# Four graph layers in one kernel: folded score terms, roots on ACT, earlier maxima, a diagonal masked in place, and readerless matmuls in two transitions

### What does this kernel compute?

```python
x = _layernorm(x + _L0_gnn_ref(x, adj, ...))   # 4 heads, clipped scores
x = _layernorm(x + _L1_gnn_ref(x, adj, ...))   # 4 heads, masked softmax
x = _layernorm(x + _L2_gnn_ref(x, adj, W, a))
x = _layernorm(x + _L3_gnn_ref(x, adj, W, a))

def _L2_gnn_ref(h, adj, W, a):
    Wh = jnp.einsum('bnf,fo->bno', h, W)
    s_i = Wh @ a[:Fout, 0]
    s_j = Wh @ a[Fout:, 0]
    e = leaky_relu(s_i[:, :, None] + s_j[:, None, :], negative_slope=0.2)
    mask = (adj > 0) | jnp.eye(N, dtype=bool)
    e = jnp.where(mask[None, :, :], e, -jnp.inf)
    return jax.nn.elu(jnp.einsum('bij,bjo->bio', softmax(e), Wh))

def _L3_gnn_ref(x, adj, W, a):          # the same for each of 4 heads,
    ...                                 # without the diagonal added to the mask
    e = jnp.where(adj[None, None] > 0, e, MASK_VAL)   # MASK_VAL = -9e15
    ...
    return jax.nn.elu(h)
```

### What was edited?

- In stages 2 and 3 the query's own term is no longer in the row of each score tile (a constant for each query cancels in the softmax). The row matmul stays and carries the shift alone. The matmuls, ACT copies, DVE subtractions and DMA loads of the high and low parts of that row are gone.
- The inverse root is computed on ACT as Exp(-0.5 Ln(var + eps)) instead of as a power on POOL, apart from three that stay on POOL.
- ELU's Relu on ACT is replaced by a minimum within DVE's addition; the other half of the addition is done before the exponential is needed. The first half's exponential of stage 3 stands before the last tile's.
- Four maxima of the first half of the keys move from the tile loop to before the first shift.
- Stage 2's diagonal is cleared within the mask and put back by POOL afterwards, so that each diagonal tile needs one mask matmul instead of two or three.
- The fallback of stage 3 compares the maxima instead of counting with 16 matmuls, and POOL spreads it.
- Matmuls whose result nobody reads (128x128 by 128x512, bf16) are added: 5, 2 and 8 going into stage 2, and 8, 2 and 8 going into stage 3.
- PE turns back stage 3's accumulators two tiles later, and the head rows' second half follows the first shift.

```diff
+BUSY = (5, 2, 8, None, 8)
+ELU3 = 15
+ROOTS1 = (3, 6)
+
 W3 = D + 1
 ODD = 2 * D
...
@@ -481,21 +476,27 @@
                 pool.tensor_scalar(mask_t[:, j, :], mask_t[:, j, :], 0.0, -BIG, ALU.is_le, ALU.mult).then_inc(s_mask2, 1)
             for j in range(BLOCKS):
                 pool.wait_ge(s_mask2, j + 1)
-                pool.tensor_tensor(diag_t[:, j, :], mask_t[:, j, j * P:(j + 1) * P], anti[:, :], ALU.mult).then_inc(s_diag, 1)
+                pool.tensor_copy(diag_t[:, j, :], mask_t[:, j, j * P:(j + 1) * P]).then_inc(s_diag, 1)
+            for j in range(BLOCKS):
+                pool.wait_ge(s_diag, j + 1)
+                own = mask_t[:, j, j * P:(j + 1) * P]
+                pool.tensor_tensor(own, own, anti[:, :], ALU.mult).then_inc(s_loops, 1)
             power(2, "", 0)
-            power(2, "", 1)
-
             pool.wait_ge(s_s1, UNITS1)
             pool.memset(qs[:, 3, :].bitcast(F32), 0.0).then_inc(s_zero, 1)
+            for j in range(BLOCKS):
+                pool.wait_ge(s_score[2], BLOCKS * (j // IB) + j + 1)
+                pool.tensor_copy(mask_t[:, j, j * P:(j + 1) * P], diag_t[:, j, :]).then_inc(s_unlooped, 1)
+            pool.wait_ge(s_vtot, 1)
             for c in range(2):
-                power(3, "", c)
-            pool.wait_ge(s_spare, 2)
+                pool.wait_ge(s_alone, c + 1)
+                for it in blocks(c):
+                    pool.tensor_scalar(spare[:, it, :], vtot[:, :], alone[:, it:it + 1], None, ALU.mult).then_inc(s_spare, 1)
+            pool.wait_ge(s_spare, BLOCKS)
             for c in range(2):
                 pool.wait_ge(s_half[3], 2 * (H - 2) + c + 1)
                 part = by_half(cs, c)[:, :, 0:F - D]
                 pool.tensor_tensor(part, part, by_half(spare, c)[:, :, 0:F - D], ALU.add).then_inc(s_fallen, 1)
-            for c in range(2):
-                power(4, "", c)
         @block.scalar
         def _(act):
@@ -514,14 +515,6 @@
                 act.activation(head_part(stage, c, name, h)[0:rows, :], ps[0:rows, head_bank(stage, e), :], ACT.Identity,
                                bias=bcol[0:rows, col, h:h + 1]).then_inc(s_head_hi, 1)
-            def rows_high(stage, c):
-
-                act.wait_ge(s_ev["row_ps"], ev("row_ps", stage, c))
-                act.wait_ge(s_sel, 5)
...
@@ -534,15 +527,13 @@
                 r = ps[0:2 * H, bank_of(3, c, "hrow"), :]
                 act.wait_ge(s_ev["hrow_ps"], ev("hrow_ps", 3, c))
-                act.activation(rowp[:, 0, cut(c)].bitcast(F32), r, ACT.Copy)
-                act.activation(rowp[:, 1, cut(c)].bitcast(F32), r, ACT.Copy, scale=1.0 - SLOPE)
-                act.activation(rowp[:, 2, cut(c)], r, ACT.Copy, scale=SLOPE).then_inc(s_ev["hrow"], 1)
+                act.activation(rowp[:, 0, cut(c)], r, ACT.Copy)
+                act.activation(rowp[:, 1, cut(c)], r, ACT.Copy, scale=1.0 - SLOPE).then_inc(s_ev["hrow"], 1)
             def place_shift(layer, c):
                 act.wait_ge(s_place_ps[layer], c + 1)
-                act.activation(rowst[ROW_SHIFT:ROW_SHIFT + 1, cut(c)],
-                               ps[ROW_SHIFT:ROW_SHIFT + 1, bank_of(layer, c, "place"), :], ACT.Copy).then_inc(s_placed[layer], 1)
+                act.activation(rowst[0:1, cut(c)], ps[0:1, bank_of(layer, c, "place"), :], ACT.Copy).then_inc(s_placed[layer], 1)
...
@@ -553,21 +544,29 @@
                     to, got = v3[:, :, c * IB:(c + 1) * IB, 0:D], got.rearrange("p (t h d) -> p h t d", h=H, d=D)
                 act.activation(to, got, ACT.Copy).then_inc(s_ev["v"], 1)
-            def keep_spare(c):
-
-                act.wait_ge(s_spare_ps, c + 1)
-                act.activation(by_half(spare, c), ps[:, 5 - c, :].rearrange("p (t f) -> p t f", f=F), ACT.Copy,
-                               scale=1.0 / NODES).then_inc(s_spare, 1)
+            def keep_vtot():
+
+                act.wait_ge(s_vtot_ps, 1)
+                act.activation(vtot[:, :], ps[:, 5, 0:F], ACT.Copy, scale=1.0 / NODES).then_inc(s_vtot, 1)
             def below_zero(stage, c):
                 act.wait_ge(s_half[stage - 1], 2 * (HEADS[stage - 1] - 1) + c + 1)
                 if stage == 4:
                     act.wait_ge(s_fallen, c + 1)
-                act.activation(by_half(neg, c), by_half(cs, c), ACT.Exp).then_inc(s_ev["ex"], 1)
-                act.wait_ge(s_ev["ex"], ev("ex", stage, c))
-                act.activation(by_half(neg, c), by_half(neg, c), ACT.Relu, scale=-1.0, bias=unit[:, 0:1]
-                               ).then_inc(s_ev["e"], 1)
+                act.activation(by_half(neg, c), by_half(cs, c), ACT.Exp).then_inc(s_ev["e"], 1)
+
+            logs_taken = [0]
+
+            def root(stage, name, c):
+
+                k = 0 if name else 1
+                r = rstd[:, k, c * IB:(c + 1) * IB]
+                act.wait_ge(s_ev["var" + name], ev("var" + name, stage, c))
+                act.activation(r, mv[:, k, c * IB:(c + 1) * IB, 1], ACT.Ln, bias=eps[:, 0:1]).then_inc(s_logs, 1)
+                logs_taken[0] += 1
+                act.wait_ge(s_logs, logs_taken[0])
+                act.activation(r, r, ACT.Exp, scale=-0.5).then_inc(s_ev["rstd" + name], 1)
             act.preload_act_table_set("natural_log_exp_and_others")
...
             for e in range(8):
                 head_high(1, e)
+                if e == ROOTS1[0]:
+                    root(1, "0", 1)
+                if e == ROOTS1[1]:
+                    root(1, "", 1)
             turned(1, 1)
             for e in range(8, 12):
                 head_high(1, e)
@@ -647,7 +651,7 @@
                     act.activation(prob1[:, n % RING1, :], prob1[:, n % RING1, :], ACT.Exp, scale=-1.0,
                                    bias=shmx[:, n % 4:n % 4 + 1], accum_out=den[:, n:n + 1]).then_inc(s_exp1, 1)
...
@@ -683,40 +687,48 @@
                     if by_act(layer, s):
                         act.wait_ge(s_open[layer], bent(layer, s))
                         relu(s)
-                place_shift(layer, 0)
+                    if s == 0:
+                        place_shift(layer, 0)
+                if layer == 3:
+                    heads_rows(1)
                 act.wait_ge(s_open[layer], bent(layer, RING - 1))
                 for s in range(total):
+                    if layer == 2 and s == ELU3:
+                        below_zero(3, 0)
                     exps(s)
                     r = s - 1 + RING
                     if r < total and by_act(layer, r):
                         relu(r)
-                    if s == ROWS_AT:
-                        rows_high(layer, 1)
                     if s == VALUES_AT:
                         keep_values(layer, 1)
                     if s == QUERIES_AT:
                         spread_queries(layer, 1)
                     if s == PLACE_AT:
                         place_shift(layer, 1)
-                    if layer == 3 and s - 1 - FALLBACK_AT in (0, 1):
-                        keep_spare(s - 1 - FALLBACK_AT)
+                    if layer == 3 and s == FALLBACK_AT + 1:
+                        keep_vtot()
             heads(2)
-            below_zero(3, 0)
+            root(3, "", 0)
             turned(3, 0)
             below_zero(3, 1)
             spread_queries(3, 0)
-            rows_high(3, 0)
+            root(3, "", 1)
             keep_values(3, 0)
             heads_rows(0)
             turned(3, 1)
-            heads_rows(1)
             heads(3)
             for c in range(2):
                 below_zero(4, c)
+                root(4, "", c)
         @block.tensor
         def _(pe):
+            def keep_busy(bank, count):
+
+                for _ in range(count):
+                    pe.matmul(ps[:, bank, :], ident_b[:, :], mask_t[:, BLOCKS - 1, 0:HALF], start=True, stop=True, skip_group_check=True)
+
             def turn_x(stage, c):
                 src = X[stage % 2]
                 if stage == 0:
@@ -757,13 +769,6 @@
                 pe.matmul(ps[:, bank_of(stage, c, name), :], aaw[:, stage - 2, kind, :], xT[:, cut(c)], start=True, stop=True
                           ).then_inc(s_ev[name + "_ps"], 1)
-            def query_rows(stage, c):
-
-                for at in (ROW_HIGH, ROW_LOW):
-                    mm = pe.matmul(ps[at:at + 1, bank_of(stage, c, "row"), :], aa[:, stage - 2, 0:1], xT[:, cut(c)],
-                                   start=True, stop=True, skip_group_check=True)
...
@@ -968,10 +973,12 @@
             contract(2, 1)
-            query_rows(2, 0)
             term_columns(2, 0)
             values(2, 0)
+            pe.wait_ge(s_mask2, BLOCKS)
+            keep_busy(2, BUSY[0])
             turn_x(2, 1)
+            keep_busy(2, BUSY[1])
             spread_term(2, 1, 1, "keys")
             pe.wait_ge(s_ev["col"], ev("col", 2, 0))
@@ -982,12 +989,15 @@
                 wide = F // HEADS[layer] + 1
                 total, lag = TILES * HEADS[layer], LAGS[layer]
-                for name in ("row2", "si", "v") + (("vsum",) if layer == 3 else ()):
```

(125 more changed lines are left out.)

60 lines of the change are left out of this document (23 added, 37 removed).

### Where does the old version spend its time?

The page is one execution under the profiler, slowest core; times in us unless marked ns, Lnnn a source line. Parts: engine busy times, 40 slices in busy tenths (PEclk is TensorE's granted clock), DMA queues, the critical chain, the costliest instruction groups (busy, mean ns, idle before and its releaser), DMA issues.

```text
span 389.7 us, 6127 instructions; the slowest of 8 cores (381.6 to 389.7 us)
## 1 busy us (share of the span) xinstructions
PE 311.0 (80%) x2162; PEld 155.8 (40%) x2162; DVE 291.8 (75%) x653; ACT 231.7 (59%) x367; POOL 115.2 (30%) x105
## 2 busy tenths in 40 slices
PE   1187899897883779999989766996978799989960
PEld 0023122222231156777867542794432333333320
DVE  0099989999779569999897656345797978786566
ACT  1043489786752448888676215761468759786640
POOL 8311012322545999999500200001100000001103
PEclk9999699998997799999999957998999989999995
DMA  6997000000002900000000000000013030100001
GB/s 121 190 182 116 1 0 3 0 2 1 3 0 28 188 2 3 2 1 3 0 2 3 3 0 0 2 3 0 5 62 110 1 110 2 55 0 3 0 0 54
DMA packets 11065, 12.23 MB, mean 31 GB/s; under 512 B 4438, under 2 KB 6870, under 8 KB 11036
## 3 DMA queue, kind: packets, MB, share of 16 engines
q0 software_dynamic: 3456, 6.29, 10.3%
q1 hardware_dynamic: 7580, 5.56, 5.4%
HBM read 17.47 MB, written 0.66 MB: 47 GB/s over the span
## 4 chain that ended last, share of the span: by engine, by line
PE 48%; DVE 30%; issue 9%; ACT 6%; DMA 4%; POOL 1%; SPq 0%; POOLq 0%; DVEq 0%; ACTq 0%
PE ps L913 6%; PE ps L1055 5%; DMA arena<-in_brow 4%; DVE vf L1249 4%; PE ps L903 4%; DVE arena L1325 4%; PE ps L923 4%; PE ps L999 3%; PE ps L1024 3%; DVE ks L1191 3%; PE ps L799 3%; PE ps L821 3%; PE ps L830 2%; DVE arena L1409 2%; PE ps L1066 2%
## 5 line engine op out<-in xcount | busy, mean ns | idle before, releaser
L678 ACT ACTIVATE arena<-mask_n,cols 128x512 f32<-128x512 f32 x38 | 27.2, 721 | 27.7 <-DVE mask_n L1495 27.6
L799 PE MATMUL ps<-xT,wts 128*32 128x512 f32 x224 | 35.5, 669 | 7.8 <-DVE ks L1191 3.1
L1409 DVE CUSTOM_DVE_ANT_0 arena<-ps,mask_n 128x1024 f32<-128x1024 f32 x32 | 39.0, 1218 | 3.5 <-PE ps L903 3.3
L647 ACT ACTIVATE arena<-arena,shmx 128x1024 f32<-128x1024 f32 x32 | 36.8, 1149 | 6.1 <-DVE shmx L1409 5.3
L1325 DVE SCALAR_TENSOR_TENSOR arena<-ps,mask_t 128x1024 f32<-128x1024 f32 x32 | 38.2, 1216 | 0.1
L585 ACT ACTIVATE arena<-arena 128x1024 f32<-128x1024 f32 x32 | 32.2, 1046 | 7.6 <-DVE arena L1325 7.6
L454 POOL TENSOR_SCALAR rstd<-mv 128x4 f32<-128x4 f32 x10 | 3.1, 308 | 111.9 <-DVE mv L1273 111.9
L913 PE MATMUL ps<-ident,arena 128*128 128x128 f32 x256 | 33.7, 274 | 0.3 <-ACT arena L624 0.3
L1055 PE MATMUL ps<-arena,v 128*33 128x512 f32 x128 | 33.9, 613 | 0.0
L465 POOL TENSOR_TENSOR cT<-cT,arena 128x512 f32<-128x512 f32 x14 | 17.9, 1278 | 53.4 <-DVE arena L1339 53.4
L913 PEld LDWEIGHTS ps<-ident,arena 128*128 128x128 f32 x256 | 29.3, 140 | 5.8 <-issue 2.1
(11 more groups left out here) (152 smaller groups left out, 638.6 us busy)
## 6 DMA issues: line engine op xcount, KB each, us to landing
mask_t<-in_adj_t POOLq DMA_DIRECT2D x16, 256.0 KB, 10.0
adj_n<-in_adj_n POOLq DMA_DIRECT2D x8, 256.0 KB, 20.9
qs<-row_d SPq DMA_DIRECT2D x3, 512.0 KB, 4.6
ks<-row_d SPq DMA_DIRECT2D x3, 512.0 KB, 3.8
x<-in_x SPq DMA_DIRECT2D x2, 256.0 KB, 8.8
out<-x SPq DMA_DIRECT2D x2, 256.0 KB, 2.3
wts<-in_wts SPq DMA_DIRECT2D x1, 448.0 KB, 20.8
arena<-in_brow SPq DMA_DIRECT2D x1, 256.0 KB, 16.9
```

The costliest lines, as they stand in the source:

```text
L647: act.activation(prob1[:, n % RING1, :], prob1[:, n % RING1, :], ACT.Exp, scale=-1.0, bias=shmx[:, n % 4:n % 4 + 1], accum_out=den[:, n:n ...
L678: act.activation(prob[:, r, :], src, ACT.Exp, bias=bias).then_inc(s_exp[layer], 1)
L799: mm = pe.matmul(ps[D * r:D * r + D, head_bank(stage, e), :], wts[:, weights(stage, name), D * h:D * h + D], xT[:, cut(c)], start=True, st ...
L1409: dve.tensor_tensor_reduce(prob1[:, n % RING1, :], pf[:, 2 * (n % 2) * HALF:(2 * (n % 2) + 2) * HALF], mask_n[:, i, :], 1.0, -LEAST, ALU.a ...
```

### How long did it take before?

| quantity | before |
| --- | --- |
| time, median of 3 runs | 392.17 us (390.62 to 392.93) |
| the profiled execution's own time | 391.51 us |
| its span on the slowest core (core 0) | 389.7 us |
| spans of the eight cores | 381.6 to 389.7 us |
| mean granted TensorE clock, all cores | 0.927 to 0.937 |
| PE busy | 311.0 us (80%) |
| DVE busy | 291.8 us (75%) |
| ACT busy | 231.7 us (59%) |
| POOL busy | 115.2 us (30%) |
| chain that ended last, by engine | PE 48%, DVE 30%, issue 9%, ACT 6%, DMA 4%, POOL 1% |

### What did the forecast say?

Around the two transitions one chain across DVE, POOL, ACT and PE was taken as the bound, no engine being full. Gains 2 + 2.5 + 6.3 + 2 + 0.5 = 13.3 us, less 0.6, gave 379.5 us, range 374.5 to 386.

### Did it help?

Faster: a run takes 3.2% less time than it did.

| quantity | before | after |
| --- | --- | --- |
| time, median | 392.24 us (4 runs, 390.62 to 392.93) | 383.25 us (4 runs, 379.30 to 389.97) |
| ratio of times | | 0.9683, 95% interval 0.9631 to 0.9735 |
| the profiled execution's own time | 391.51 us | 379.30 us |
| its span on the slowest core | 389.7 us (core 0) | 377.6 us (core 5) |
| mean granted TensorE clock of the cores, as a share of full speed | 0.927 to 0.937 | 0.942 to 0.959 |

The ratio times 392.24 us is 379.8 us, 12.4 us less than before.

The account below looks back on a forecast made before the run.

Parts of the forecast that it names:

- first transition: The first of the kernel's transitions: forecast to gain nothing, because DVE is full there.
- the view that no engine is full: Around the two transitions: one chain crosses DVE, POOL, ACT and PE, so what leaves it shortens the run.
- Into layer 2: Transition up to layer 2's first score: 2 us gained from the root, readerless matmuls and dropped query rows.
- Layer 2's tiles: Layer 2's tile loop: 2.5 us gained as query rows, low parts and four maxima leave.
- Into layer 3: Chain from ACT's Exp to layer 3's shift: 6.3 us gained, from 3, 2 more and 1.3 net.
- The forecast 2 us more for the second half: Into layer 3: the second half's accumulators no longer wait behind the first half's transposes, 2 us gained.
- The start of layer 3: After layer 3's shift: head-row copies and eight readerless matmuls lose 1 us, offset by the dropped row copies.
- Four maxima ahead of the shift: Maxima moved from the loop's start; into layer 3, with the count dropped, 1.3 us net gain.
- Layer 3's loop: PE waited 5.0 us for the copy ahead of the turn-back; taking it two tiles later recovers perhaps 2 us.
- The end: The end of the kernel: 0.5 us gained from the roots.
- The other side: 33 readerless matmuls at the lower clock, mostly on the chain, lose 15 us: near 398 us; slower 0.03.
- the 0.6 us taken off for slips: Whole kernel: allowance subtracted from the summed gain of 13.3 us, leaving 12.7 us.

### Why was the prediction right in the sum, and where its terms were wrong?

**The outcome and its main cause.** The kernel became faster by a ratio of 0.9683 (0.9631 to 0.9735), 12.4 us of 392.2, against a forecast of 379.5 us, 12.7 us less. From layer 2's second residual half to the end, the mean of the cores fell from 171.5 to 159.3 us. The main cause is work and waits removed from the chain in the transitions into layers 2 and 3 and in layer 2's tiles, where 2.2, 5.5 and 4.1 us went. It is not TensorE's clock: without the matmuls whose result nobody reads, the cores spent 37.4 us of this part at the lower level, more than the 34.7 before the change, and took 159.8 us. The largest single part that was run by itself is the fold, which takes the queries' own terms out of the row of each score tile: alone, on the kernel before, it gave a ratio of 0.9866 (0.9797 to 0.9936), and 5.5 us in the traces, 3.7 of them in layer 2's tiles. Second, taking layer 3's turn-backs two tiles later: put back alone, it cost 3.1 us in that layer. The ELU, the roots, the diagonal in the mask and the dropped count were not undone by themselves; what the first two gave is read from the traces only, and what the diagonal gave is not known. The parts don't add up to the whole, since they share waits and the clock.

**What the forecast read from the kernel before.** In the first transition DVE was full, busy 8.63 of the 9.00 us from 115 to 124 on core 0, and from layer 0's first residual to the start of A nothing was gained (131.0 and 131.6 us). In the two transitions the view that no engine is full holds from 225 to 232 us (PE 4.75, DVE 4.09, ACT 1.29 of 7.00 us) and not from 270 to 282, where PE was busy 11.05 of 12.00 us, the count included.

**Into layer 2 (up to its first exponential forecast 2 us, measured 2.2): right.** From the residual to the end of the normalization 5.0 us became 3.8. The root gave 0.78 of this, where 0.9 was forecast: from the end of the statistics to the start of the normalization 1.46 us became 0.68 on all eight cores, with 0.31 + 0.21 us on ACT instead of POOL's 0.23 + 1.04 and its handovers. On ACT the exponential starts 0.02 us after the end of the logarithm (218.27 and 218.29, core 5). The other 0.4 is the normalization itself, which took 1.53 us beside a memset on POOL before (L1290 and L489, core 0) and 1.12 without one after (L1264, core 5); whether the memset was the cause was not run. That the clock was low at the shift's transposes is right: on core 0 before, they took 1.88 us at a granted clock of 0.50, and in the earlier trace rows 1.05 at 1.00. The readerless matmuls were to give back that difference, 0.8 us. After, the transposes took 0.99 us on core 0, at 1.00, and 1.81 on core 5, at 0.50. Without all the readerless matmuls each core had 13.7 or 17.1 us at 0.50 in A and B, against 0 to 6.8 with them, and the way to the first exponential is 1.0 us longer (17.5 against 16.6). The dropped query rows gave nothing ahead of that exponential: with the fold alone it stayed at 18.8 us.

**Layer 2's tiles (forecast 2.5, measured 4.1): right in kind, too small.** The fold alone brought 24.0 to 20.3 us. The forecast had counted only core 0, whose loop went from 22.9 to 19.9, 3.0 less; three other cores took 25.8 to 25.9 before, with 20.5 instead of 13.7 us at the lower clock in A and B, and they make the other 1.1 us of the mean. Without the readerless matmuls the changed kernel's loop takes 20.5 instead of 19.9.

**Into layer 3 (forecast 6.3, measured 5.5): one part right, one too large, one right by luck.** From layer 2's last exponential to the end of the first half's normalization 6.7 became 3.3 us (forecast 3): ELU's exponential now runs before the last softmax exponential, its Relu is gone, and the root is short (from the end of the statistics to the normalization 0.67 us on core 5, 1.54 on core 0 before). The forecast 2 us more for the second half were 0.8 (10.7 to 9.9): that chain is not bound by its accumulators but by DVE's order, in which two maxima stand ahead of the second half's addition and the values' sum ahead of its normalization, and both wait for the projections of the first half. The chain after shows it (core 5): the projections (L769), the maxima (L1219), the addition (L1257), and later ACT's copy of the values (L545) and their sum (L1201).

```profile
259.33 1.11 PE ps L769 x2
260.46 0.21 DVE vf L1219
...
261.16 0.60 DVE vf L1219
...
261.77 0.62 DVE w L1257
...
264.99 0.49 ACT v L545
...
265.58 0.70 DVE vsum L1201
```

From there to the shift 8.7 became 7.4 us, the 1.3 that was forecast for dropping the count of the mask's columns against moving four maxima ahead. That they agree is luck. The fold, which the forecast had not put into this term, took this stretch to 6.4 us by itself while the second half's chain before it grew from 10.7 to 11.5; and the four maxima cost 1.1 us here.

**The start of layer 3 (forecast 1 us lost, made good by dropped row copies): this step failed.** The way from the shift to the end of the first exponential went from 3.4 to 6.8 us, 3.4 lost, where the forecast held ACT's row copies and the eight readerless matmuls to cost 1 us together. It has three parts. 1.5 us is the eight readerless matmuls, which end after the shift is ready: at 273.81 where the shift stood at 271.41 on core 0, since they took 0.42 us each, at a mean granted clock of 0.51 (from 270.40 to 273.80). Leaving them out gave 5.3 us. 0.9 us is the order, with ACT's two bends and two row copies after the shift instead of in its wait; with the old order as well it took 4.4 us. The last 1.0 us was not taken apart; there ACT waits 1.61 us for PE's score, against 0.99 before the change. The shift's transposes started at the very 273.81 at which the eighth readerless matmul ended.

**Four maxima ahead of the shift: priced too low.** The forecast held that they cost there and are repaid in the loops. Put back into the loops, they cost layer 2's loop 0.9 us and save 3.7 us in all (one execution each): 1.1 at each shift, and 1.7 between layer 3's shift and first exponential, where without them no core was at the lower clock. The 1.1 us at each shift (0.7 on core 0 at layer 2's) and the 0.9 us stand on all cores, so this part of the change lost at least 1.3 us; the other 2.4 go with a clock that differs from execution to execution (core 0's mean was 0.956 and 0.946 in two of the changed kernel's runs), and the whole time (0.965 of the kernel before) lies within the changed kernel's interval.

**Layer 3's loop (forecast 2 us gained): the mechanism was right, and the gain was spent.** PE had waited 5.0 us for the copy ahead of the turn-backs. With the old place in the changed kernel PE waits 6.0 us again and the layer is 3.1 us longer; on the one core whose clock was no worse for it, 2.2 us. Yet from layer 3's first shift to the end the two kernels took 102.5 and 102.2 us, as the start had lost 3.4 us. The view that this wait merely moved to another engine fell by this run.

**The end (forecast 0.5 us): not seen.** From the last turn-back's copy to the end it took 13.26 us before (376.48 to 389.74) and 13.2 after. The last normalization no longer waits 0.48 us for POOL. But the root of the first half now stands on ACT ahead of the second half's exponential, and it waits itself for DVE's statistics (L1245), although that exponential's input was ready at 366.54. So DVE waits 0.46 us for the exponential (L557):

```profile
369.46 0.30 ACT L566 ACTIVATE rstd<-mv,eps 128x4 f32<-128x4 f32 x1 [5.95 <-DVE mv L1245]
369.79 0.20 ACT L569 ACTIVATE rstd<-rstd 128x4 f32<-128x4 f32 x1
369.90 0.61 ACT L557 ACTIVATE xT<-cT 128x512 f32<-128x512 f32 x1
```

```profile
370.61 0.69 DVE L1259 SCALAR_TENSOR_TENSOR w<-xT,w 128x512 f32<-128x512 f32 x1 [0.46 <-ACT xT L557]
```

**The other side (readerless matmuls on the chain at the lower clock, near 398 us) did not come.** In places they did run at a granted clock of 0.50, 0.42 us each instead of 0.22: 5 to 16 of the 31 to 33 that the trace after shows on a core. Yet removed altogether they change the traces' 159.3 to 159.8 us, as they give 1.6 us in layer 2's stretches and take 1.2 at layer 3's start. The whole times (0.9753 with the interval 0.9692 to 0.9814 without them, 0.9683 with the interval 0.9631 to 0.9735 with them) don't settle which is faster.

So that the sum came so near is in part luck: a term that was 1.6 us too small in layer 2's tiles, and the 0.6 us taken off for slips, covered terms too large by 0.8 into layer 3 and by 2.2 from its start to the end.

### What carries over to other kernels?

Price a transition by its chain, and for each instruction that is moved ask on both sides what it now stands ahead of. Here ACT's bends and row copies stood within a wait of ACT before and behind the shift after, and with the old order layer 3's first exponential came 0.9 us earlier. Matmuls that hold up the clock, as the 33 did here (0 to 6.8 us at 0.50 in A and B with them, 13.7 or 17.1 without), belong where they end before their successor's input is ready even at 0.42 us each. Eight of them directly ahead of each shift's transposes gave 1.0 us in layer 2's two stretches and took 1.9 at layer 3's start. The four maxima that stood ahead of a hand-over cost 1.1 us there by themselves, and may have cost again through TensorE's clock: from A to E the cores spent 17.7 us at the lower clock with them and 12.8 without; one execution points to this and doesn't prove it. A clock that differs between cores also hides in a mean: compare cores that spent the same time at the lower level, as in layer 2's tiles before, with 22.8 to 23.2 us at 13.7 and 25.8 to 25.9 at 20.5.

### What did the runs show of the hardware?

The same 512-column bf16 matmuls took 0.42 us each in core 5 (3.41 us for eight) and 0.22 in core 0 (1.73 for eight) of one execution, at a granted clock of 0.50 and 1.00. The eight transposes of a shift took 1.88 us at 0.50 and 1.05 at 1.00 on core 0 of the kernel before.

Cores that run the same program differ in this way: from the shift of layer 2 to the end of its first exponential they took 4.4, 6.0 or 7.0 to 7.1 us after the change, where all had taken 5.8 before. In this stretch the clock was at 0.50 for 5.5 to 5.8 us on all eight cores before; after, it was so for 0 us on the five cores with 4.4, for 2.2 on the one with 6.0 and for 3.5 and 4.0 on the two with 7.0 and 7.1.
